# The attention part's engine programs are issued from fixed lines of letters instead of a table of ticks

### What is the reference?

```python
def reference(x, ...):
    xn = layernorm(x)
    # attention, residuals inside
    s = xn + global_latent_attn(rmsnorm(xn, norm1_w), g_wq, g_kv_down, g_k_up, g_v_up, g_wo)
    s = s + local_gqa_attn(rmsnorm(s, norm2_w), l_wq, l_wk, l_wv, l_wo)
    # feed-forward with fake-quantised weights and LoRA
    h = gelu(qat_lora_linear(xn, W_fc, b_fc, A_fc, B_fc))
    g = silu(qat_lora_linear(h, W_proj, b_proj, A_proj, B_proj))
    return x + s * g

def sdpa(q, k, v, mask):          # q and k with rope, then normed per head
    scores = einsum('bhqd,bhkd->bhqk', q, k) / sqrt(HD)
    probs = softmax(where(mask, scores, -1e30))
    return einsum('bhqk,bhkd->bhqd', probs, v)
```

### What does the change do?

The program orders of TensorE, ScalarE, VectorE and GpSimd in the attention part are written as strings. In TensorE's, `S` is one step of scores, `V` one step of values, and a letter from a to z stands for 1 to 26 fillers, taken in the order of before. In the strings of the others each letter is a kind of item, and the items of one kind keep their order. The order of the kinds among each other is new: in the string of TensorE steps of scores stand in twos in many places, and steps of values too, and in the local spans the fillers stand in larger groups (`h` is 8, one piece of projection). The work, the tiles, the banks and the waits inside each item are those of before. SyncE, which issues the DMAs, keeps the table of ticks.

```diff
+ORDER = {
+    "PE":
+        "zzzzzzzrSSVSVSVrSVeSdSVVeSnVbSdVaSVeSfSSSSVVVzSeVSVVgSSSSVVVzShSVVVSvVVVzSSgSVaSVaSVVSaSbVSaVSVVdSeScSkS"
...
+        "eVdVSSViSaSgSVVSVVVSVVSSVVSSVVSSVSVShSVViSoScVVVfSmVdScVkSVSSSSVVSVrShSSSzbSVVVShSbShVVVSpSSpSlVVVzVVVzV"
...
+        "SVVSaSgVSSaVVoSSVVSVVSSVVSSVVScSgVSbSVVeSbSaVVSVVSSVVSSVVSSVSSVVSSSVVSVVSVVSpSSVVcSVVSdSVVSdSVSdSVVSbSaS"
...
+        "hSVVVSzcSVVVhSnSoSpSoSVVVzbVSVVhSiSVVoSVmSpSVVhSiSVnSzaSVVVkSoShSSzaSVVVSzmShVSVVhSpShSVVVzhSVVVoSiSzaVS"
...
+    "ACT":
...
+    "DVE":
...
+    "POOL":
...
+}
+LETTERS = {
+    "ACT": {"E": "exp", "L": "ln", "X": "ex", "a": "lat", "q": "q", "k": "kv", "x": "xt", "t": "qt", "u": "kt",
...
+def in_line(engine):
+
+    waiting = {}
+    for tick in sorted(AGENDA[engine]):
+        for it in agenda(engine, tick):
+            waiting.setdefault(it[0], []).append(it)
+    if engine == "ACT":
+        waiting["exp"] = [("exp", n) for n in range(N_STEPS)]
+    taken = {kind: 0 for kind in waiting}
+    for letter in ORDER[engine]:
+        kind = LETTERS[engine][letter]
+        taken[kind] += 1
+        yield waiting[kind][taken[kind] - 1]
...
-        for c in CORES:
-            work = spare(c)
-            for tick in range(T0[c], T0[c] + TICKS[c]):
-                for m in VALUES.get(tick, []):
-                    values(m)
-                if tick in STEP_AT:
-                    scores(STEP_AT[tick])
-                for _ in EMIT.get(tick, []):
+        work = itertools.chain.from_iterable(spare(c) for c in CORES)
+        scored = valued = 0
+        for letter in ORDER["PE"]:
+            if letter == "S":
+                scores(scored)
+                scored += 1
+            elif letter == "V":
+                values(valued)
+                valued += 1
+            else:
+                for _ in range(ord(letter) - 96):
                     next(work)
...
-        for c in CORES:
-            for tick in range(T0[c], T0[c] + TICKS[c]):
-
-                todo = agenda("ACT", tick)
...
+        for it in in_line("ACT"):
+            if it[0] == "exp":
+                exponent(it[1])
+            else:
                 item(*it)
...
-        for tick in range(T_END):
-            for it in agenda("DVE", tick):
-                item(*it)
+        for it in in_line("DVE"):
+            item(*it)
...
-        for tick in range(T_END):
-            for it in agenda("POOL", tick):
-                item(*it)
+        for it in in_line("POOL"):
+            item(*it)
```

More of the change, by code:

```diff
@@ L1 @@
+import itertools
 import math
@@ L387, in agenda @@
     return sorted(AGENDA[engine].get(tick, []), key=lambda it: URGENT.get(it[0], 0 if it in SLOT else 3))
+ORDER = {
+    "PE":
+        "zzzzzzzrSSVSVSVrSVeSdSVVeSnVbSdVaSVeSfSSSSVVVzSeVSVVgSSSSVVVzShSVVVSvVVVzSSgSVaSVaSVVSaSbVSaSVVSdSeScSkS"
+        "VVVVSSVVVeSfScSbShSSSdSVVVVVSVVSjSpSShSSoVVVVVSVVcScSmSbVVVSVVSVVSjSpSSgSaSfSVVVVSVVSVSjSlShSbSSVVVVVVVp"
+        "SSoVVVSSVcVhSVSVeSSfScSgScSVVVVVSVVSVScSbSVbSVVSbSoVVSVVSVdSVVSeSSVfVSaSgVVSSgSjSSVVSVVSVVSVVSVbSdSjVVSS"
+        "jShSSfSaVVVVVVeSVbSVhSbVSaVbSbVcSSSVVSVVSVaSVbSVbSVgSbVShSVVSSpSShSSgSaSVVVVVSVVVSVVSVkSSfSfSeVVSVVSVVSV"
+        "aSVgShVShSVVSfSbSiSfVVSSVVVSVVaSVdSVhSSVVdSaSfSeVVSVVSVcSVaSVaSVaSVVSaSVaSVaSdSVSVVSbSaSlSVVVSVVSVVSbSVb"
+        "SVbSVaSVaSVcSdSaSVbVVSSfShScVVSVVVSSVViSSVVSVVSSVSVSVSVSSpShSbSSVVVSVVVVlSVaSViSVaSViSVSbVfSSVVSSSSVVSVV"
+        "VaSSVViSVbSVbSVcSVbSVcSdVaSkVSVSbSgScSdVVVVSVVSSVVSSVjSVaSVcSVaScSbSVaSVVScSdSSVVVVSVVSVVSjSVhSVVSdSVlSS"
+        "eVdVSSViSaSgSVVSVVVSVVSSVVSSVVSSVSVShSVViSoScVVVfSmVdScVkSVSSSSVVSVrShSSSzbSVVVShSbShVVVSpSSpSlVVVzVVVzV"
+        "VVSbSeSbScSdSSaVVSVVVSSVVfSeSShSVVSVVSVVSVjSSfSeScSSdSVVVVVVVhSSjSSSSpVVVVSVVVlSdSaSkSSVVVSSVVVVjSSkSSeV"
+        "VVVgVcSSbVVhSShSaSaSSSShVVVVVVVpSSjSShVVSSVVVVVeSSkSSVVVVSVaSVVSaSVbScSaSdVcVVSSeSgSiSSSSVVVVVVVVjSSeVaV"
+        "dSSVSbSgSaVVSVVVSSVVSVdSdVcSaSlSVVSjSaSeScSaSVVVVSVVVVaSiVSVSVScSiSVVSVVlSVVShSVVSShVSSVVSdShVVSSVVbSVVS"
+        "SVVSaSgVSSaVVoSSVVSVVSSVVSSVVScSgVSbSVVeSbSaVVSVVSSVVSSVVSSVSSVVSSSVVSVVSVVSpSSVVcSVVSdSVVSdSVSdSVVSbSaS"
+        "nSVVSVVSVVSVVSgSSVVgSSVVgSVSdSVVSdSbSkVVSVVSVVShSVbSVVSdSVVSiSVSeSSVVVSjSbStSVVSVVSVVSVVSlSVVSeSVbSVSiSV"
+        "SVVSgSSpSVVSVVSVVSVVSaSVVSSVVSSVSVShSVShSVVSVVSVhSVVSrSVVSpSVVShSVSzfSSVVVShSSVVVSVVSpSVVSjSVVSpSSVVnSSV"
+        "VjScSeSeVVSgSiVVVkSVhSVVSrSVVSjSVVSpSVVSSVSiSVViSoSVVViShVSiSVVoSsShSVVVoShSsSVVoSViSnSuSVVVpSoSoSbVVVSz"
+        "hSjSVVVnSjVVVzbSgShSVpSVVhSkVSqVShSVnSwSVVVoShSVhSViSVvSzdSVVaVSwSlShVVSVgSzhSfSVVVSzfVSVVhSiSVoSVmSVpSn"
+        "SdVVSVmSzaSVVkSVjSrSiVVSVmSzaSVVVSwSiSqSVVVlSySVhVVSpSVVVzcSfShSVpSVVhSkVdSmVShVSnSwSVVVoSkSfShShShVSVVz"
+        "hSVVVSzcSVVVhSnSoSpSoSVVVzbVSVVhSiSVVoSVmSpSVVhSiSVnSzaSVVVkSoShSSzaSVVVSzmShVSVVhSpShSVVVzhSVVVoSiSzaVS"
+        "VVhShSVpVShSVkStSfSVVVmSwSVVhVShSoVSViSVvSzdSVVaVSwSlShVVSVgSzhSfSVVVSzfVSVVhShSVpSVhSVkSqSiSVVVmSwSVVhV"
+        "ShSoVSViSVvSzdSVVaVSwSlShVVSVgSzhSfSVVVSzeVSVVSSVSVVpSxSlSdVVVSpSVVSVSxSVVShSpVShSVVpSVhShVVhSnVbSsSbVaV"
+        "iSiVShShVVVzzl",
+    "ACT":
+        "llmmllmmwwwwwwwwssalalqqmkxmqqnklntuxqmlqktuxnqqkmntuxtuEEEELXalaEmEqELXqExEqEnLEXqEElELXEmxqnEELqXEElEL"
+        "XnEmxqEqELXElmxnLXaaEEEEEEEEEEELXlEnEEmEEErELXEEEElEEmELXnEEEEErEElLXEmEEEEnLEEXEEEEErEElLXEEmEEnEELXEEE"
+        "rEEELEEXaEEalEEEEEEEELXmEElEEnEEmEEEErELXEEElEEElEEmEEnmELXEEEEEEEErEELXEllEEmEEEmEEEEEEnLXEElEEEEmErEEE"
+        "LEXElEEmEEEEnEEEELXEEEErEEEEEELEXEaEaEEEEEEEEEEEEElLXEmEEEEEnEEElEEEEEmELXErEEEEEEElEEElEEEnLmEXmEEEEEEE"
+        "EEEEErEELXlEEEEEmlEEEEEmEEnEEELXEEEEEEElrEEmEEEEEEELXEElEEEmEnEEEEEEEEELXEErEEEEEEEEEEEaELXaEELXEnErELXE"
+        "EEEELXEEEnEELXEErELXEEnErLXEnLXraLEEEEXEaEEEEELEXEEEEnEELXEEErEEEELXEEEEnEEELXrEEEEEEELnEXEEErEELXEEEEEE"
+        "nEELXEErEEEELXEEaaEEEEEEEEELEXEEEEEnEEEErEELXEEEEEEnEEEEELXEEEEErEEEEELXEEEEnEEEEEEELXEErEEEEEEEEELXnEEE"
+        "EEEEEEEELXrEEEEEEEEEEELEXEEEEEEErEEEEEEEELXrEEEEEEEEEEErEEEELXEEErEEEEEEEEEEEELXEEEEEnEEEEEEEEEELXEEEEEE"
+        "EEEEnEQEEEELXEEQCEECQEECCEEQEECCEEQEEELXnEECCQEECQEECEECEEQCEEEEELXCnCEQEECCEEQCEECEEECCEEEELXEELXQnEErE"
+        "LXCECrEELQXErECECrQELXEEELCXnQCEEELXEQCCnEELXEnLXCCEEEQELXnEQCECEELXECELCXnEQEEECCLXQEELnEXCCEQEELXQECCE"
+        "nELXECCELXEQEEEnCLXCEQEELXECCEQEnLXECCQEELXECELQnCEXEECCQELXECECLQnEXELXCCEEEEQLXnECEQCELEXECEQLnCEXEEEC"
+        "ECELXQELXnEQCCELXEEECCQEnELXCCELXEEQELXEnCQCEEELXEQCCELnXECECEEQELXQECCEnELXECCEQLXEQCECLXnEECCELXEQEEEn"
+        "LXCECEQELXECECLEnXQEEECCLXQEELnEXCCEQEELXQECCEnELXECCELXEQEEEnLXECCEQELXECECLEnXQEEECCLXQEELnEXCCEQEELXQ"
+        "ECCEnELXECCELEXEQQELCECXECQCELXCECEQELXCECQEECECQLXECQECECQLXCEQCCELXEQCCEQECCELXCECLX",
+    "DVE":
+        "llnnxlxlnnxxAWWWllnnalbacndblcndabcadbcdlMnMkablcMdknatMubcldkManbtucMdlnktauMbcMdltuqqkaMOnbOcxdlqMqnka"
+        "tubscxdOMOlqnqMktauxbscOdMOlqnqkxaMtubcsOdMOtuslMqnlqxMkanObcOdxqlMlqknanxtbucsdMxOOlqlqMnnxkatulxbscOdM"
+        "nOxlqMnqkaxtbucsdOMOtusMwwqlwnqMxkawlbOcndwOxMqwlqklwannbxtcMduswxOwOqwqllMnnxwkatubxcsdwMOOlnxwqwlqMkna"
+        "wxbtucsdOwOtusMmmMmqqkmMaOOmqbmcMdqkmamtusbOcMdmOqqMktmamusmbOcmdmOMqqktmamusMmbOcmdOmMtusmmMmqmmqkMamOm"
+        "bOcqdMmqmktamuMsbOcOdmqqmMktamusbMcOdOmqqmkmamtMubscdOOmtMusmmMmmmmqmqkmamMOObmcqdmqmkMamtmubscOdOmqmMqk"
+        "mamtmuMsmObmcOdmqqmMkmamtmusOMbmcOdtus1M1MLOOOO22MsLOOsLOMOTLsqTqTLMkabscTdLqTqMLkabcdMtuXqqkaMbcXdtuqXq"
+        "kaMbtcduXtuXqMqkaOMbOcOdOsMOOsOMOsXqqMktausbqcMdqktauqMXbqckdaMtubcMdtuqqkaOMbOcXdqqMktauMbOcOdqqXkMatuO"
+        "bOcMdqqktauMXbOcOdMtuMqqkaObOcMdXqqMktauObOcMdXqqMktauObOcMdqXqMktuaObMcOdtuMXqqkaOMbOcdqqMktaubXcOdOMqq"
+        "MktauOMbOcXdqqktauMObcOdMtuXMqqkaOMbcOdqqMktaXbucOdOMqqktaMuXbOcOdMqqMktuaXbOcOdMtuqMqkaObOcMdXqqMktauOb"
+        "McOdqqXkMatuObOcMdqqktauMXbOcOdMtuMqqkaObOcMdXqqMktauObMcOdqqXkMatuObOcMdqqktauMXbOcOdMtuMOXOMOMXMOXOMOM"
+        "XzzOzMzXOMXMOOOOOOOO",
+    "POOL":
+        "wMMMMMMMMMMMMMMMMMMMMMMMMMMMMMMMMMMMMMMMMMMMMMMMMMMMMMMMMMMMMMMMMMMMMMMMMMMMMMMMMMMMMMMMMMMMMMMMMMMMMMMM"
+        "MMMMMMMMMMMMMMMMMMMMMMMMMMMMMMMMMMMMMMMMMMMMMMMMMMMMMMMMMMMMMMMMMMMMMMMMMMMMMMMQMQQQQQQQMMMQQQQQQMQQMMQQ"
+        "QQMMMMMMMQMQMMMMMQQMWMMQMQMMMQMQMMMQQMMMMMMQQMMQQMMMMMMQQMMMQMQMMMQQMMQMQMMMMMQQMMMMQMQMMMQQMMQQMMMMQQMM"
+        "MQQMMMQQMMMMMMQQMMQQMMMMQQMMMMMMQQMMQQMMMMQQMMMMMQQMMQMQMMMQQMMMMMQQMQMQMMMMQQMQQMMMMMQMQMMMMQQMMMMQQMMM"
+        "QMQMMMQQMMQMQMMMMMQMQMMMMQQMMMMQQMMMQMQMMMQQMMQMQMMMMMMQQQQMMMQQMMMQQMMQQMMMQQMQQMMQQMQQMMQQMQMQMM",
+}
@@ new lines @@
+LETTERS = {
+    "ACT": {"E": "exp", "L": "ln", "X": "ex", "a": "lat", "q": "q", "k": "kv", "x": "xt", "t": "qt", "u": "kt",
+            "n": "norm_r", "r": "r2", "l": "ln_r", "m": "ln_q", "w": "w1", "s": "sines", "Q": "q_round", "C":
+            "cor"},
[4 rows of a table added]
+}
+def in_line(engine):
[10 more added lines that the diff above has]
+        yield waiting[kind][taken[kind] - 1]
+    assert all(taken[kind] == len(waiting[kind]) for kind in waiting), taken
@@ L928, in pe_program @@
```

(28 more changed lines are left out.)

### Where does the old version spend its time?

The page is one execution under the profiler, slowest core; times in us unless marked ns, Lnnn a source line. Parts: engine busy times, 40 slices in busy tenths (PEclk is TensorE's granted clock), DMA queues, the critical chain, the costliest instruction groups (busy, mean ns, idle before and its releaser), DMA issues.

```text
span 2691.5 us, 46535 instructions; the slowest of 8 cores (2678.6 to 2691.5 us)
## 1 busy us (share of the span) xinstructions
PE 2283.5 (85%) x14256; PEld 970.2 (36%) x14256; DVE 1605.9 (60%) x2339; ACT 1400.2 (52%) x2006; POOL 628.6 (23%) x1002
## 2 busy tenths in 40 slices
PE   2668889888687889888888878877999999899997
PEld 1223333223232223344443434333444444344443
DVE  6576475656775744346766667633556555466665
ACT  4456677775366667765555655555555555011111
POOL 5021110001111100345565556564000000111111
PEclk9788999899799989998999989988999999999999
DMA  5321233333434451235243332355842346655554
GB/s 173 93 83 59 79 116 108 134 118 110 156 116 139 123 150 37 67 128 140 99 136 106 121 128 83 101 182 156 266 139 85 112 149 218 229 210 192 184 207 137
DMA packets 167583, 361.28 MB, mean 134 GB/s; under 512 B 24032, under 2 KB 80352, under 8 KB 164400
## 3 DMA queue, kind: packets, MB, share of 16 engines
q1 hardware_dynamic: 151888, 306.38, 34.5%
q0 software_dynamic: 14400, 47.72, 6.0%
q10 hardware_dynamic: 1056, 4.19, 0.5%
HBM read 237.66 MB, written 124.78 MB: 135 GB/s over the span
## 4 chain that ended last, share of the span: by engine, by line
PE 57%; DVE 15%; issue 12%; ACT 8%; DMA 6%; DVEq 1%; POOL 0%; SPq 0%; ACTq 0%; POOLq 0%
PE ps L975 13%; PE ps L969 12%; PE ps L910 6%; PE ps L729 6%; PE ps L893 5%; PE ps L784 5%; PE ps L920 4%; ACT arena L1044 3%; DMA arena<-W_proj 2%; DVE arena L1468 2%; ACT arena L1054 1%; DVE arena L1350 1%; PE ps L753 1%; DVE arena L1478 1%; DMA arena<-norm_w 1%
## 5 line engine op out<-in xcount | busy, mean ns | idle before, releaser
L1044 ACT ACTIVATE arena<-ps 128x1024 bf16<-128x1024 f32 (+2 forms) x768 | 736.4, 974 | 475.8 <-PE ps L893 472.3
L1742 POOL TENSOR_SCALAR_AFFINE_SELECT arena<-arena 128x256 bf16<-128x256 bf16 x512 | 248.5, 494 | 1158.5 <-ACT arena L1044 1157.0
L893 PE MATMUL ps<-arena 64*128 64x512 bf16 (+2 forms) x1984 | 302.5, 338 | 125.9 <-ACT arena L1044 118.0
L1619 DVE SCALAR_TENSOR_TENSOR arena<-ps,arena 128x512 f32<-128x512 f32 x416 | 281.5, 690 | 199.7 <-ACT arena L1220 129.7
L969 PE MATMUL ps<-arena 128*128 128x512 f16 x1792 | 394.6, 380 | 4.8 <-ACT arena L1233 3.3
L975 PE MATMUL ps<-arena 128*128 128x512 f16 x1792 | 387.9, 379 | 8.5 <-DMA arena<-wpjd 3.4
L910 PE MATMUL ps<-arena 128*64 128x512 bf16 (+2 forms) x1984 | 316.5, 354 | 20.9 <-DVE arena L1439 17.2
L784 PE MATMUL ps<-arena 128*128 128x512 bf16 x1024 | 296.7, 406 | 34.3 <-DVE arena L1510 23.1
L729 PE MATMUL ps<-arena 128*128 128x512 f16 x1024 | 291.3, 402 | 37.3 <-DVE arena L1530 18.1
L920 PE MATMUL ps<-arena 128*64 128x512 bf16 (+3 forms) x1664 | 303.3, 373 | 0.0
L975 PEld LDWEIGHTS ps<-arena 128*128 128x128 f16 x1792 | 174.9, 98 | 221.2 <-issue 11.1
(11 more groups left out here) (154 smaller groups left out, 2631.4 us busy)
## 6 DMA issues: line engine op xcount, KB each, us to landing
arena<-W_fc SPq DMA_DIRECT2D x64, 512.0 KB, 4.1
arena<-W_proj SPq DMA_DIRECT2D x64, 512.0 KB, 4.9
hd<-arena SPq DMA_DIRECT2D x64, 512.0 KB, 3.4
arena<-hd SPq DMA_DIRECT2D x16, 2048.0 KB, 7.9
arena<-x SPq DMA_DIRECT2D x32, 512.0 KB, 4.0
arena<-x POOLq DMA_DIRECT2D x32, 512.0 KB, 6.1
out<-arena POOLq DMA_DIRECT2D x31, 512.0 KB, 6.9
arena<-wfcd SPq DMA_DIRECT2D x16, 896.0 KB, 7.3
```

The costliest lines, as they stand in the source:

```text
L893: i = t.matmul(bank(2 * score_pair(n) + h)[:, s0:s1], k1f[u // 4 % 2][64 * h:64 * h + 64, p // 4, 128 * kc:128 * (kc + 1)], q1f[u % 2][64 ...
L1044: s_.activation(ptb[n % N_PT][:, :, q0:q1], ps[:, 1024 * j:1024 * (j + 1)].rearrange("p (h q) -> p h q", h=2)[:, :, q0:q1], AF.Exp, scale= ...
L1619: v.scalar_tensor_tensor(dst, product_bank, 1.0, a, ALU.bypass, ALU.add).then_inc(sem_, 1)
L1742: i = p.affine_select(out=ap, in_=ap, pattern=[[0, 2], [1, 128]], compare_op=ALU.is_ge, fill=0.0, base=0, channel_multiplier=-1)
```

### How long did it take before?

| | before |
| --- | --- |
| median of 3 runs | 2698.57 us (2696.79 to 2700.65) |
| profiled execution | 2693.11 us |
| span of its slowest core (5) | 2691.5 us |
| spans of the cores | 2678.6 to 2691.5 us |
| PE busy | 2283.5 us (85%) |
| DVE busy | 1605.9 us (60%) |
| ACT busy | 1400.2 us (52%) |
| POOL busy | 628.6 us (23%) |
| granted TensorE clock, by core | 0.938 to 0.947 |
| chain that ended last | PE 57%, DVE 15%, issue 12%, ACT 8%, DMA 6% |

### Did it help?

Run time went down by 6.3%.

| | before | after |
| --- | --- | --- |
| median | 2699.57 us (4 runs) | 2529.16 us (4 runs) |
| ratio to before, 95% interval | | 0.9365 (0.9347 to 0.9383) |
| profiled execution | 2693.11 us | 2530.05 us |
| span of its slowest core (5 in both) | 2691.5 us | 2528.5 us |
| PE busy | 2283.5 us | 2216.8 us |

The kernel is 6.35% faster. The prediction was 2640 us with a range of 2575 to 2705 us: right in its direction, too small by two thirds of the gain.

The account below looks back on a forecast made before the run. The prediction took TensorE as nearest to the limit in attention, though not full, and left feed-forward unchanged: 2698.6 - 44 (changes of kind) - 15 (waits) = 2640 us, range 2575 to 2705 us.

Parts of the forecast that it names:

- The changes of kind: TensorE in attention: 400 fewer changes between scores, fillers and values, at about 0.11 us each, save 44 us.
- That twos are a gain in themselves: Long global spans, 528 steps: twos halve the three changes per step, up to 790 fewer; the new line keeps twos partly.
- The waits: TensorE in attention: order by readiness shortens scores' 118.0 us wait for exponentials and waits for transposes and evictions; net 15 us.
- The way to the other side: Four engines' fixed lines fit one set of durations; later multiplications or transposes stop TensorE: some 2725 us; chance of slower 0.20.
- The clock: TensorE's granted clock, 0.92 to 0.94 in the attention stretches looked at, is left as it is.

### Why was the prediction wrong?

**The main cause.** The kernel went from 2699.57 to 2529.16 us (ratio 0.9365, 0.9347 to 0.9383) because the four lines, the fixed orders in which TensorE, ScalarE, VectorE and GpSimd take their items, were written as one set in which TensorE comes to fewer items before their inputs or their bank are ready, and changes its kind of matmul (scores, values, fillers) 1591 instead of 2057 times. TensorE's waits for engines and DMAs fell from 389.3 to 291.9 us, its busy time from 2283.5 to 2216.8 us. By kernels that exchanged one part at a time, the 170 us split into three: some 40 us came when only the lines of ScalarE, VectorE and GpSimd were fitted to TensorE's old line, by a rule that takes the item that can start first (ratio 0.9851, 0.9817 to 0.9884); some 82 us when TensorE's line was then replaced by that of the change with the others fitted by the same rule (0.9546, 0.9528 to 0.9564); and some 49 us by the better fit of the lines of the change itself (0.9365). In these three steps TensorE's waits fell by 21.6, 27.5 and 48.3 us and its busy time by 12.3, 51.2 and 3.2 us. The split depends on the rule with which I fitted lines; the sum does not.

**The changes of kind: right in size.** The prediction took 400 fewer changes between scores, fillers and values at 0.11 us, 44 us. The line has 466 fewer, 51 us by that price. That the count comes so near is in part luck: the prediction counted only the long global spans, where 357 are gone; the other 109 went elsewhere. Taking the twos of the change (two steps of scores, then two of values) apart again, 171 more changes, cost some 22 us (0.9446 against 0.9365), 0.13 us each, 0.08 to 0.17 us by the intervals. And TensorE's new line, with other lines fitted alike, had 51.2 us less busy time (2271.2 to 2220.0). The Trainium skill, on the page "TensorEngine Tiling (Array Packing)", section "Key Properties", says that a change of the tiling mode drains TensorE. The trace agrees so far as it goes: scores are 64*128, fillers 128*128 and values 128*64, and where the kind changes the next matmul starts 0.32 us after the last one, not 0.21.

**That twos are a gain in themselves: wrong.** The prediction looked for new waits from twos only where the scores have one pair of banks. Joining two steps everywhere in the long global spans, with the other engines' lines as before, took 648 changes away and made the kernel 39 us slower (1.0145, 1.0127 to 1.0163): the scores waited 105.5 instead of 54.8 us for exponentials in just those spans, with two pairs of banks. With the other lines fitted it was still 22 us slower than the unjoined line (2679.85 against 2658.08 us). The change has twos in the same spans and gains. That it has them where the exponentials are done would explain this, but no run shows it step by step; over the whole span its scores wait 76.4 us for exponentials, against 118.0 us before.

**The waits: this step failed.** The prediction counted 15 us net for them. They fell by 97 us. The step named what could be shortened, the scores' waits for exponentials (118.0 us) and those for transposes and evictions, and then counted only 15 us, since scores standing in twos where they have one pair of banks would bring new waits. Those did not come: in the local spans, which have one pair, the scores' wait fell from 45.6 to 21.4 us, and over the whole span by 41.6 us. Of the others, 271 of 389.3 us, those of projections and transposes for VectorE went furthest: the output projection waited 23.1 us for the copy of turned queries, now 0.3; the queries' projection 18.1 us for the residual's addition, now 0.3; the transposes of the normalised input 44.8 us, now 24.6. In the local spans two of these stood for banks that VectorE had not yet emptied (23.1 and 15.4 us). Other waits grew, which the prediction had not named: the turns' wait for the rope went from 29.1 to 64.9 us and the values' wait for the multiplication from 17.2 to 31.2 us. Against a fall of 97 us in all they did not weigh much. The gain did not lie mainly in the long global spans either, where the prediction counted its changes of kind. They gave 55.3 of 163.0 us between the profiled executions; the local spans gave 70.8 us, the start with the first span 25.3 us (some 7 us of it, by estimate, work that had moved behind the cut), the short fifth span 12.2 us.

**The way to the other side: a real mechanism, in the wrong case.** The prediction named, at 2725 us, lines that fit one set of durations and stop TensorE when the others come later. It did not happen in the change, but it does happen, and is larger than thought. With TensorE's new line and the old lines of the others (91 items moved ahead, so that nothing waits for ever) the kernel took 3012.28 us (1.1171, 1.1128 to 1.1214), with the old TensorE line and the new others (102 items moved ahead) 3064.08 us in its profiled execution. Lines fitted to the old TensorE line with a step of values taken as 0.85 us instead of 0.43 us, and with loads of weight tiles taken as 3.5 instead of some 5 us, took 2792.45 us; with the durations of the trace 2658.08 us. The Trainium skill, "TensorE: Matmul & The Clock Gate", section "Architectural detail: the array is 16× 32×32, not 1× 128×128", calls ScalarE's and VectorE's queues strict FIFO. The trace agrees: in the first of these two ScalarE waited 128.1 us for weight tiles, 11.6 us before the change. At one such wait, of 9.85 us, scores issued at 1308.66 us had their exponential only behind it, at 1318.52 us, and TensorE waited 3.97 us. Over the whole span TensorE waited 144.9 us for exponentials there, with the durations of the trace 79.8 us.

**The clock: left as it was, and small.** The granted clock of the profiled core went from 0.939 to 0.945. The busy time fell by 66.6 us, 15 us more than the changes of kind explain. With only the lines of the other three engines fitted, and TensorE's matmuls in their old order, it fell by 12.3 us, and the granted clock was 0.944. So nearly all of the 15 us comes without a change of kind, with fewer waits and a higher clock; no run separates the clock from anything else that fewer waits do to busy time.

**What stays open.** Which of the many single moves of the change gives the last 49 us over lines fitted by my rule was not tried. Nor was the step of values put right without the loads, so their shares in the 134 us between 2792.45 and 2658.08 us are not known.

### What carries over to other kernels?

Where several engines run fixed programs, judge an order as one set: moving one engine's items without the others' cost 12% here, moving all together saved 6%. Write such orders from durations read off the trace, compute and transfers alike; with the values taken twice too long and the loads of weight tiles too short, the same rule gave a loss of 3.2% instead of a gain of 1.5%. Group matmuls of one kind only where the inputs of the whole group are ready, since a saved change of 0.11 us is lost to the first wait of that length: joined everywhere in the long global spans, 648 fewer changes made the kernel 39 us slower.

### What did the runs show of the hardware?

The granted TensorE clock roughly followed TensorE's waits from kernel to kernel, all with the same work. Of the profiled core of each:

| kernel | PE waits | granted clock |
| --- | --- | --- |
| the change | 291.9 us | 0.945 |
| the change, twos apart | 294.5 us | 0.945 |
| the change, other lines fitted | 340.2 us | 0.942 |
| TensorE's line of before, others fitted | 367.7 us | 0.944 |
| before | 389.3 us | 0.939 |
| before, joined, others fitted | 422.6 us | 0.936 |
| before, joined | 459.1 us | 0.926 |
| TensorE's line of before, others fitted with wrong durations | 463.3 us | 0.924 |
| the same, joined | 534.4 us | 0.914 |
| TensorE's old line, others of the change | 643.6 us | 0.884 |
| TensorE's new line, old others | 649.6 us | 0.884 |

So more waiting came with more busy time. The cleanest pair has TensorE's old line in both kernels, that is the same matmuls in the same order: from before to the kernel with the other three lines of the change the waits grew by 254 us, but the span by 371 us (2691.5 to 3062.4), and PE's busy time by 118 us (2283.5 to 2401.4). What a lower clock does to a matmul stands in the trace of before, from 730 to 740 us, where the granted clock was 0.53, so mostly the lower of its two levels (1.2 GHz):

```profile
737.36 0.64 PE L910 MATMUL ps<-arena 128*64 128x512 bf16 x2
737.79 0.64 PE L920 MATMUL ps<-arena 128*64 128x512 bf16 x2
```

The two rows of a step of values start 0.43 us apart, against 0.21 us at the higher level. In the same trace the clock was 1.00 from 650 to 660 us, with PE busy 6.23 us and two pauses of 2.92 and 2.37 us up to 661.80 us, and 0.54 from 660 to 670 us. It fits this that joined steps, with 648 changes fewer, cut the busy time by 30 or 40 us and not by 71, but no run separates the two.
